# A recurrent layer with added TensorE products, and its cell state in SBUF instead of PSUM

## What was changed

The cell and its tanh move to SBUF. At the end of each step TensorE runs 5 products of 256 columns in steps that also make a part of the gate inputs, and 8 in the others. They read weights of the layer, write PSUM bank 7, are read by nobody, wait for nothing and signal nothing.

```diff
-        cells, tc = ps[:, 7, 0:2 * B], ps[:, 7, 2 * B:3 * B]
+        cells, tc = sb("cells", [P, 2 * B])[:, :], sb("tc", [P, B])
         cell = cells.rearrange("p (b k) -> p b k", k=2)[:, :, 1]
...
+            def busy(n):
+                for _ in range(n):
+                    nc.tensor.matmul(ps[:, 7, 0:2 * P], Vp[:, 0, 0:P], Vp[:, 0, 0:2 * P],
+                                     start=True, stop=True, skip_group_check=True)
+
             def steps(i, last_round):
                 for s in range(2 * STEPS):
...
                     if piece < GATES * Q and not (last_round and s >= STEPS):
                         gate_inputs(2 * i + (s // STEPS + 1), 3 - bank0, piece // Q, piece % Q)
                     between(t)
+                    busy(5 if piece < GATES * Q and not (last_round and s >= STEPS) else 8)
             steps(0, False)
```

## What the kernel has to compute

```python
def step(carry, xs):
    h, c = carry
    xi_t, xf_t, xg_t, xo_t = xs
    i_t = sigmoid(xi_t + h @ V_i)
    f_t = sigmoid(xf_t + h @ V_f)      # not used below
    g_t = tanh(xg_t + h @ V_c)
    o_t = sigmoid(xo_t + h @ V_o)
    c_new = h * c + i_t * g_t
    h_new = o_t * tanh(c_new)
    return (h_new, c_new), h_new
_, hs = lax.scan(step, (h0, c0), (xi, xf, xg, xo))     # 256 steps
x = x + swapaxes(hs, 0, 1)
```

## Baseline

| what | before |
|---|---|
| median of 3 runs | 1304.97 us (1302.19 to 1304.99) |
| the profiled execution | 1305.85 us, span 1303.8 us |
| the recurrent layer, first to last scan | 152.5 to 632.2 us, 256 scans |
| granted TensorE clock, mean of the span | 0.742 |
| granted clock, 192 to 198 us / 198 to 204 us | 0.84 / 0.73 |
| granted clock, 400 to 440 us / 560 to 600 us | 0.50 / 0.50 |
| TensorE matmul busy, 400 to 440 us / 560 to 600 us | 36.55 / 30.24 us of 40 |
| gate function of L567, reads PSUM and writes SBUF | 198 ns |
| tanh of the cell, L576, reads and writes PSUM | 182 ns |
| scan, L949 | 300 ns |

### Its profile

How to read it: one execution, slowest core, us unless ns; L and a number is a source line. 1 busy time by engine, 2 the same in 40 slices (tenths; PEclk the granted TensorE clock), 3 DMA queues, 4 the chain that set the end, 5 groups by cost and what they waited for, 6 DMA issues and landing times.

```text
span 1303.8 us, 26846 instructions
## 1 busy us (share of the span) xinstructions
PE 972.3 (75%) x8347; PEld 701.1 (54%) x8348; DVE 729.7 (56%) x2743; ACT 435.6 (33%) x1663; POOL 298.3 (23%) x292
## 2 busy tenths in 40 slices
PE   0830899988878977875597855498999988888960
PEld 0310677766656655554464333365777666666640
DVE  5889466655646655544754898632333334455325
ACT  1710423224522225322356543132333332233320
POOL 1057000000000000000000003677772076000676
PEclk9975655655555555555598968698999999899995
DMA  6000240000000000000000240232332233111443
GB/s 166 1 0 0 116 200 2 2 2 2 2 2 2 2 2 2 2 2 1 2 0 1 74 136 19 67 102 92 102 102 75 57 92 95 42 46 51 118 128 95
DMA packets 81517, 65.23 MB, mean 50 GB/s; under 512 B 12675, under 2 KB 75014, under 8 KB 80518
## 3 DMA queue, kind: packets, MB, share of 16 engines
q1 hardware_dynamic: 65440, 44.33, 11.1%
q0 software_dynamic: 8192, 16.79, 4.5%
q10 hardware_dynamic: 7782, 2.77, 0.9%
HBM read 30.82 MB, written 33.03 MB: 49 GB/s over the span
## 4 chain that ended last, share of the span: by engine, by line
PE 50%; DVE 18%; ACT 10%; issue 9%; POOL 9%; DVEq 2%; DMA 1%; SPq 1%; ACTq 0%; POOLq 0%
PE ps L1399 11%; PE ps L1566 7%; PE ps L1549 7%; PE ps L1340 5%; DVE ps L949 4%; PE ps L1557 4%; POOL x_slots L439 4%; DVE h_hi L954 3%; ACT keep_i L567 3%; ACT ps L576 3%; POOL nrm L451 3%; POOL cols L451 2%; PE ps L1470 2%; PE ps L1447 2%; PE ps L1461 2%
## 5 line engine op out<-in xcount | busy, mean ns | idle before, releaser
L439 POOL DMA_INDIRECT x_slots<-nrm,slot x128 | 124.0, 968 | 723.1 <-DVE slot L1130 684.7
L1176 DVE TENSOR_TENSOR hid<-ps,hid 128x512 f32<-128x512 f32 x156 | 107.8, 691 | 159.8 <-PE ps L1549 103.0
L1399 PE MATMUL ps<-h_hi,Vp 128*128 128x32 f16 x2295 | 108.4, 190 | 90.3 <-DVE h_hi L954 90.1
L1566 PE MATMUL ps<-hid 128*128 x1248 | 168.5, 279 | 2.9 <-DVE y_out L1183 2.9
L1549 PE MATMUL ps<-hid,x_T 128*128 x312 | 170.4, 630 | 0.1
L1399 PEld LDWEIGHTS ps<-h_hi,Vp 128*128 128x128 bf16 x2295 | 83.4, 106 | 146.9 <-DVE h_hi L954 145.0
L1566 PEld LDWEIGHTS ps<-hid 128*128 128x128 f32 x1248 | 154.9, 195 | 3.7 <-issue 3.7
L640 ACT ACTIVATE hid<-ps 128x512 f32<-128x512 f32 x156 | 93.1, 597 | 188.1 <-PE ps L1557 188.1
L1340 PE MATMUL ps<-cols,Ux 128*128 128x128 f32 x384 | 149.6, 492 | 0.0
L949 DVE TENSOR_TENSOR_SCAN ps<-keep_i,g_hc 128x64 f32<-128x64 f32 x256 | 76.8, 300 | 126.6 <-ACT g_hc L570 124.4
L1557 PEld LDWEIGHTS ps<-ident,hid 128*128 128x128 f32 x624 | 78.0, 145 | 99.8 <-issue 69.3
(11 more groups left out here) (215 smaller groups left out, 1456.7 us busy)
## 6 DMA issues: line engine op xcount, KB each, us to landing
x_in<-x_slots SPq DMA_DIRECT2D x156, 64.0 KB
y_slots<-y_out SPq DMA_DIRECT2D x156, 64.0 KB
x_slots<-hid SPq DMA_DIRECT2D x6, 1344.0 KB, 13.0
rows<-x SPq DMA_DIRECT2D x8, 512.0 KB, 10.1
hid<-L_ffn_W SPq DMA_DIRECT2D x16, 256.0 KB, 5.2
out<-rows SPq DMA_DIRECT2D x10, 256.0 KB
hid<-L_ffn_b SPq DMA_DIRECT2D x1, 2048.0 KB, 9.7
x_slots<-nrm,slot POOLq DMA_INDIRECT x128, 2.2
```

The source lines that it names most:

```text
L439: nc.gpsimd.indirect_dma_start(x_slots[n], bass.IndirectOffsetOnAxis(ap=slot[:, k, g:g + 1], axis=0), nrm[:, g, :], None).then_inc(scatter ...
L1176: nc.vector.tensor_tensor(h_pre[:, v, :], ps[:, v, :], b1e[:, bass.ds(e * F, F)], ALU.add).then_inc(biased, 1)
L1399: mm = nc.tensor.matmul(ps[:, bank0 + k, col:col + B], Vp[:, part, k * P:(k + 1) * P], h[:, :], start=False, stop=True, skip_group_check=True)
L1566: last = nc.tensor.matmul(ps[:, 6, 0:D], h_T[:, v, j * P:(j + 1) * P], w2e[:, bass.ds(e * F + j * D, D)], start=(j == 0), stop=(j == J - 1))
```

## On the chip

Change in run time: +0.8%.

| | before | after |
|---|---|---|
| median | 1304.49 us (4 runs, 1302.19 to 1304.99) | 1314.45 us (4 runs, 1312.49 to 1316.69) |
| ratio, 95% interval | | 1.008 (1.0059 to 1.0101) |
| span of the profiled execution | 1303.8 us | 1311.4 us |
| mean granted clock | 0.742 | 0.919 |
| first to last scan | 479.7 us | 488.3 us |

The kernel became 10 us slower. In the profiled executions the span grew by 7.6 us: 8.6 us more between the first and the last scan of the recurrent layer, 1.1 us less ahead of it and 0.1 us more behind it. The change does what it says to the clock, and it makes the layer slower all the same.

The account below looks back on a forecast made before the run. The prediction took a chain through TensorE, ScalarE and VectorE, not TensorE alone, to set the end. Its terms summed as 1305 - 5 + 12 + 4 + 4 = 1320 us, range 1299 to 1370.

Parts of the forecast that it names:

- The chain through all engines sets the end, TensorE does not.: Recurrent layer: products of h, gate functions and tanh, scan and h set the end; other TensorE work lies in the gap.
- 5 us saved by the clock, 0.02 in each step.: Recurrent layer, 256 steps: the higher clock was taken to save 0.02 us a step, 5 us in all.
- 12 us for products that overhang h_hi in 48 steps: First 64 steps: in 48, five products exceed the 0.34 us of TensorE idle time by 0.26 us, costing 12 us.
- eight just fit in the steps without a gate input: Steps making no gate input: eight added products, put at 1.0 us at the higher level, were claimed to just fit.
- 4 us left over from the lower level.: Recurrent layer: 5 steps' worth of lengthening, 4 us, allowed for what is left of the lower clock level.
- such a step grows by 0.9 us: Steps at the lower clock level: without idle TensorE time before h_hi, five products would lengthen one by about 0.9 us.
- 4 us for the tanh, for its write to SBUF.: Tanh in each step: writing SBUF, priced by a gate function's 198 ns against 182, adds 0.016 us a step, 4 us.

## Looking back

### Why the range held and two of its terms were wrong

The main cause of the result: the change moves the cell and its tanh from PSUM to SBUF to free a bank, and both lie on the chain that sets the end: in each of the 256 steps the tanh takes 232 ns instead of 182, and VectorE waits that much longer for it (94.7 us in all instead of 82.1). With that move alone the kernel took 1316.02 us, 11.9 more than before (ratio 1.0086, 1.0069 to 1.0103). With the added products alone, and the cell left in PSUM, it took 1300.29 us, 3.9 less (0.9973, 0.9963 to 0.9982). The two sum to 8 us slower; together they measured 10.0 (1.0080, 1.0059 to 1.0101), and 8.6 in the layer against 13.2 - 3.8 = 9.4. No collision of the two is needed to explain it, and within the scatter of the medians none is seen.

The prediction said 1320 us, 1299 to 1370, slower. The measured time is 1314.45. The direction was right, but two terms missed by far, in opposite directions, and a third was 2.6 us too large. Its steps one by one (h_hi and h_lo are the high and the low part of h; the lower level is a granted clock of 0.50, the higher 1.00):

- **The chain through all engines sets the end, TensorE does not.** This held. The granted clock went from 0.50 to 1.00 in nearly the whole layer, and with the products added but the cell left in PSUM the layer of 256 steps gained only 3.8 us of 479.7.
- **5 us saved by the clock, 0.02 in each step.** Held: averaged over more than a hundred steps behind 420 us, a step went from 1.874 to 1.852 us with the cell in PSUM and from 1.925 to 1.900 with it in SBUF. The two steps that it was read from differ by only 0.01, so the 0.02 was a choice, and a good one. The layer as a whole shows 3.8 us with the cell in PSUM (479.7 to 475.9) and 4.6 with it in SBUF (492.9 without the products, 488.3 with them), since some 1 us of the gain is lost in its first steps, before the clock has risen. TensorE's turn in a step is 18 products of 32 columns. The nine of h_hi take 0.32 us at the lower level and 0.33 at the higher before h_lo lets the next nine start, so the clock gives nothing there; from the first of these to what follows it is 0.35 us at the lower level and 0.32 at the higher, and that is the gain.
- **12 us for products that overhang h_hi in 48 steps** (five products, a gate input and half an aggregation in each). This step failed: with five products nothing overhangs. A product took 0.108 us (five loads of weights in 0.54 us), near the 0.12 estimated (twice the 0.07 that the prediction read for 128 columns would be 0.14), but the room was misread. The prediction took the 0.34 us that the matmul row before h_hi shows as idle, and these count from the modelled end of the last matmul; the row of the weight loads had 0.53 us idle at the same place. So it was at the lower level, where the prediction saw no idle TensorE time at all: the weight loads sat idle for 0.37 us before h_hi (at 403.73 us). In such a step of the changed kernel, the first added weights load at 197.08 and those of h_hi at 197.74, a room of 0.66 us for 0.54 of work. With seven products, 0.76 us of loads, those steps did lengthen, by 0.1 us, and the layer by 5.6. That eight just fit in the steps without a gate input held but for two steps near 330 us, where TensorE waits for VectorE before its transposes; they grew by 0.13 us each.
- **4 us left over from the lower level.** This term was 2.6 us too large. The clock was 1.00 from 157 us on, when the layer was 6 us old. The scans start at 151.38, 153.30, 156.22, 158.48 and 160.38 us: two steps of 2.92 and 2.26 us, 1.4 us over in all. The estimate that such a step grows by 0.9 us came out near (2.92 against 1.9), though it doesn't follow from its own figures: five products of 0.24 us with no idle time before them are 1.2. There were only two such steps, the second in part, and not five.
- **4 us for the tanh, for its write to SBUF.** This step failed too, and it is where the loss is: the place of the cell and its tanh cost 13.2 us in the layer. The write was sized rightly in the tanh's own row (198 ns for 182 with only the tanh in SBUF), but that kernel's layer grew by 6.7 us, since VectorE's part from h_hi to h_lo, which reads the tanh, grew by some 8 ns a step as well. And ScalarE's read of the cell from SBUF was put at nothing: with the cell in SBUF as well the tanh takes 230 ns and the layer grows by another 6.5.

So 12 us that never came stood in for some 9 that weren't foreseen; that the total came near is luck.

The row of a gate function gave the price of the write, and no row of the kernel before has ScalarE reading 32 columns from SBUF, so the read had no price from the profile. The Trainium skill, "VectorE: DVE Perf Modes", in its section on the TRN2 errata, gives ScalarE 224 cycles plus the columns from SBUF against 172 from PSUM; at the 1.2 GHz of the same table that is an estimate of 52 / 1.2 = 43 ns for the read. The traces agree in direction and roughly in size: 34 ns, 232 against 198. By its rule the read alone would have added 11 us and told that the move costs more than the clock gives.

The same table has VectorE faster from SBUF (58 cycles against 120). The traces do not show that in the chain: h_hi takes 193 ns with the tanh read from SBUF and 187 with it read from PSUM, and only the scan, which reads SBUF in both and now writes it, became 9 ns shorter. Here the measurement decides.

Behind the layer a faster clock saves 2 us in one place (32 transposes in 3.87 us instead of 5.94), but in the two profiled executions it does not reach the end: from the last scan to the end it is 671.6 us before and 671.7 after. Whether it is given back in another wait stays open. The same stretch varied from 668.6 to 671.7 us over the six profiled kernels, those at the lower clock in the layer among them, and so small a gain can't be told from that.

### What to carry to other kernels

When a change needs a PSUM bank, price what it evicts first: a value that goes from VectorE through ScalarE and back in every step of a chain cost some 25 ns a step here for each of its two tiles in SBUF. The higher clock of TensorE gave back 0.02 us a step, and didn't make up for it: TensorE's own turn is only a third of the step (0.65 of 1.9 us). Work that nobody reads was free in the gaps of this chain where it ended before the next turn; count the room by the weight load's idle time, not from the modelled end of the matmul. If the products are wanted, add zeros into a bank that TensorE already owns: that kept the cell in PSUM and took the kernel from 10 us slower to 4 us faster than before.

### What the runs showed of the hardware

- Granted clock: at 0.50, TensorE was busy in 162.85 of 200 us before (400 to 600 us) and the clock stayed there. With the added products TensorE was busy in 3.92 us of 152 to 156 us and in 4.00 of the next 4, the clock rose at 157 us, and it did not fall again in the layer. Busy records alone don't tell the rise, though: the kernel before was busy in 2.90 and 4.00 us of the same two stretches and its clock was 1.00 from 160 to 162 us but back at 0.50 from 164 on, and from 182 to 192 us its records were busy without a gap (10.00 of 10.00 us) with the clock at 0.50. The Trainium skill, "TensorE: Matmul & The Clock Gate", in its part on the clock gate, says that the lower clock is the default and activity releases it; the trace agrees in that more work brought the higher clock (from 0.54 to 1.00 between 160 and 400 us), while the gapless stretch at 0.50 shows that busy time as the profile has it, with modelled ends, can't be taken for that activity. Products of zeros did it as well as products of weights (1.00 in both).
- A ScalarE tanh of 128x32 float32 took 182 ns from PSUM to PSUM, 198 from PSUM to SBUF and 232 from SBUF to SBUF. The Trainium skill, "ScalarE: Activation LUTs", in its step-by-step section, calls PSUM the lower-latency destination; the 16 ns between the first two agree.
- With seven added products the nine products of h_hi began 0.21 us later and ran in 0.23 us, with h_lo ready behind them, where the wait for h_lo otherwise makes it 0.33. By these two figures a delay of up to 0.1 us ahead of them costs the chain nothing, which is an estimate; the steps themselves grew by 0.1 us and not by 0.21.
